# Earlier neighbour searches, a last layer in two parts, and inverse norms spread by GpSimd in a ConvNeXt block with a window graph layer

### What does this kernel compute?

```python
h = conv7x7_depthwise(x) + conv_b                   # 24 channels
h = layernorm_over_channels(h)
h = gelu(h @ w1 + b1) @ w2 + b2                     # 24 -> 96 -> 24
x = h * layer_scale + x                             # residual sum

y = (fc1(x) + fc1_b) * fc1_s + fc1_t                # 1x1, 24 -> 24
nodes = windows_of_8x8(y)                           # 49 windows of 64 nodes
xn = nodes / norm(nodes)
idx = top_k(-(sq - 2 * xn @ xn.T + sq.T), 9)        # the nearest nodes, the node itself among them
feat = concat([x_i, nodes[idx] - x_i])
h = max_over_neighbours(gelu((feat @ ew + eb) * es + et))    # 48 -> 48
out = (fc2(h) + fc2_b) * fc2_s + fc2_t + x          # 1x1, 48 -> 24
```

### Which lines change?

Three things. In the stage of the strips VectorE searches a unit's distances ahead of the point's residual sum and other work, not behind it. GpSimd does the spreading of the inverse norms itself, right after its power, and VectorE's copy of that work goes. The last strip's last layer is formed in two parts, each with its own sum and store: four of its seven windows in bank 0 ahead of the last unit's own term, the other three in bank 1 at the end.

```diff
@@ -69,7 +70,6 @@
 MLP_AT = {(1, 1): ("fc1", 0), (2, 1): ("norm", 0), (3, 0): ("fc1", 1), (4, 0): ("turn", 0), (4, 1): ("norm", 1),
           (5, 0): ("project", 0), (5, 1): ("resa", 0), (6, 0): ("resb", 0), (6, 1): ("turn", 1), (7, 0): ("project", 1),
           (7, 1): ("resa", 1), (8, 0): ("resb", 1)}
-MLP_SPREAD_AT = {(4, 0): 0, (6, 0): 1}
 MLP_DIST_AT = {(5, 0): 0, (5, 1): 1, (6, 1): 2}
 
 SLOT_OP = {}
@@ -99,6 +99,10 @@
 def found(n):
 
     return 4 * n + 2 * windows(n)
+
+
+LAST = NSTRIP - 1
+EARLY = 4
 
 
 def last_unit(st):
...
@@ -250,9 +254,9 @@
                     sp.dma_start(idxb[NN * v:NN * v + NN, k].rearrange("p i n q k -> p (i n q k)"), spread
                                  ).then_inc(idx_in[k], 16)
 
-            def store(st):
-                sp.wait_ge(s["fin_done"], st + 1)
-                sp.dma_start(out[:, L * st:L * st + L], x1[:, L * st:L * st + L]).then_inc(s["out_done"], 16)
+            def store(st, at, count):
+                sp.wait_ge(s["fin_done"], count)
+                sp.dma_start(out[:, at], x1[:, at]).then_inc(s["out_done"], 16)
 
             load_channels(0, CB // 2, half_in)
             load_channels(CB // 2, CB, conv_in[0])
@@ -269,9 +273,10 @@
                     pass_idx(n + 3)
                 op, st = SLOT_OP.get(n - 1, (None, 0))
                 if op == "fc2":
-                    store(st)
-            store(NSTRIP - 1)
-            sp.wait_ge(s["out_done"], 16 * NSTRIP)
+                    store(st, slice(L * st, L * st + L), st + 1)
+            store(LAST, slice(L * LAST, L * LAST + NN * EARLY), LAST + 1)
+            store(LAST, slice(L * LAST + NN * EARLY, PIX), LAST + 2)
+            sp.wait_ge(s["out_done"], 16 * (NSTRIP + 1))
 
         @block.gpsimd
         def _(pool):
...
@@ -333,8 +339,15 @@
 
             def inv_norm(st):
                 pool.wait_ge(s["nv_done"], st + 1)
-                at_least(pool, s["rne_done"], st)
+                at_least(pool, s["rn_mm"], st)
                 nc.gpsimd.tensor_tensor(rn[:, :], nv[:, :], mhalf[0:KP, :], ALU.pow).then_inc(s["rn_done"], 1)
+                pool.wait_ge(s["rn_done"], st + 1)
+                nc.gpsimd.tensor_tensor(hsq[:, :], hsq[:, :], rn[:, :], ALU.mult).then_inc(s["hrn_done"], 1)
+                nc.gpsimd.tensor_copy(rne[:, :, :, 0:C].rearrange("p w g c -> p (w g) c"),
+                                      rn[:, :].unsqueeze(2).broadcast_to([KP, NCH * IMGS, C]))
+                pool.wait_ge(s["hrn_done"], st + 1)
+                nc.gpsimd.tensor_tensor(rne[:, :, :, C].rearrange("p w g -> p (w g)"), hsq[:, :], rn[:, :], ALU.mult
+                                        ).then_inc(s["rne_done"], 1)
 
             def unit_nodes(st):
                 pool.wait_ge(s["rnt_done"], st + 1)
...
@@ -591,28 +604,23 @@
             def norms(st, bk):
 
                 dve.wait_ge(s["norm_mm"], st + 1)
-                at_least(dve, s["rn_done"], st)
+                at_least(dve, s["rne_done"], st)
                 nc.vector.tensor_scalar(nv[:, :], bank[0:KP, bk, 0:NCH * IMGS], 1e-24, None, ALU.max)
                 nc.vector.tensor_scalar(hsq[:, :], bank[0:KP, bk, 0:NCH * IMGS], -0.5, None, ALU.mult
                                         ).then_inc(s["nv_done"], 1)
 
-            def spread_norm(st):
-
-                dve.wait_ge(s["rn_done"], st + 1)
-                dve.wait_ge(s["nv_done"], st + 1)
-                at_least(dve, s["rn_mm"], st)
-                nc.vector.tensor_tensor(hsq[:, :], hsq[:, :], rn[:, :], ALU.mult).then_inc(s["hrn_done"], 1)
-                nc.vector.tensor_copy(rne[:, :, :, 0:C].rearrange("p w g c -> p (w g) c"),
-                                      rn[:, :].unsqueeze(2).broadcast_to([KP, NCH * IMGS, C]))
-                dve.wait_ge(s["hrn_done"], st + 1)
-                nc.vector.tensor_tensor(rne[:, :, :, C].rearrange("p w g -> p (w g)"), hsq[:, :], rn[:, :], ALU.mult
-                                        ).then_inc(s["rne_done"], 1)
-
             def final(st, bk):
 
                 dve.wait_ge(s["fc2_mm"], st + 1)
                 at = slice(L * st, L * st + L)
                 nc.vector.scalar_tensor_tensor(x1[:, at], bank[:, bk, 0:L], c2[:, 0:1], x1[:, at],
+                                               ALU.add, ALU.add).then_inc(s["fin_done"], 1)
+
+            def final_of_last(bk, a, b, part):
+
+                dve.wait_ge(s["fc2_mm"], LAST + 1 + part)
+                at = slice(L * LAST + a, L * LAST + b)
+                nc.vector.scalar_tensor_tensor(x1[:, at], bank[:, bk, a:b], c2[:, 0:1], x1[:, at],
                                                ALU.add, ALU.add).then_inc(s["fin_done"], 1)
...
@@ -671,20 +679,17 @@
             take_turned(1)
             dve.wait_ge(s["xres_in"], 16)
             dve.wait_ge(s["pool_set"], 1)
-            dve.wait_ge(s["rne_set"], 1)
             for m in range(NSTRIP + 1):
                 normalise(m + 3)
                 for point in range(2):
-                    if (m, point) in MLP_SPREAD_AT:
-                        spread_norm(MLP_SPREAD_AT[m, point])
+                    if (m, point) in MLP_DIST_AT:
+                        top8(MLP_DIST_AT[m, point])
+                        find8(MLP_DIST_AT[m, point])
                     prepare(*MLP_AT.get((m, point), (None, 0)))
                     if point == 0 and m:
                         residual(m - 1)
                     if point == 0:
                         take_turned(m + 2)
-                    if (m, point) in MLP_DIST_AT:
-                        top8(MLP_DIST_AT[m, point])
-                        find8(MLP_DIST_AT[m, point])
             prepare(*MLP_AT[NSTRIP + 1, 0])
             dve.wait_ge(s["act_set"], 2)
             one_hot(0)
@@ -695,15 +700,13 @@
                 prepare(*SLOT_OP.get(n, (None, 0)))
                 if n + 1 < NU:
                     one_hot(n + 1)
-                op, st = SLOT_OP.get(n - 1, (None, 0))
-                if op == "norm":
-                    spread_norm(st)
                 if n + 3 < NU:
                     top8(n + 3)
                     find8(n + 3)
+            final_of_last(MISC, 0, NN * EARLY, 0)
             best(NU - 1, 0)
             best(NU - 1, 1)
-            prepare("fc2", NSTRIP - 1)
+            final_of_last(LAST_BANK, NN * EARLY, L, 1)
 
         @block.tensor
         def _(pe):
...
@@ -815,17 +818,22 @@
                                   skip_group_check=True)
                 last.then_inc(s["self_mm"], 1)
 
+            def last_layer(st, bk, a, b):
+
+                for q in range(2):
+                    for odd in range(2):
+                        first = a + (NSTRIP * st + a + odd) % 2
+                        if first >= b:
+                            continue
+                        to = bank[64 * q:64 * q + 64, bk, 0:L].rearrange("p (w i) -> p w i", i=NN)
+                        last = mm(to[:, first:b:2, :], f2[0:GR, odd].rearrange("p i c -> p (i c)"),
+                                  og[0:GR, q, NSTRIP * st + first:NSTRIP * st + b:2, :],
+                                  start=odd == 0 or b - a == 1, stop=True, skip_group_check=True)
+                last.then_inc(s["fc2_mm"], 1)
+
             def fc2(st, bk):
                 pe.wait_ge(s["og_done"], 2 * (last_unit(st) + 1))
-                for q in range(2):
-                    for odd in range(2):
-                        first = (NSTRIP * st + odd) % 2
-                        count = (NSTRIP - first + 1) // 2
-                        to = bank[64 * q:64 * q + 64, bk, 0:L].rearrange("p (w i) -> p w i", i=NN)
-                        last = mm(to[:, first:NSTRIP:2, :], f2[0:GR, odd].rearrange("p i c -> p (i c)"),
-                                  og[0:GR, q, NSTRIP * st + first:NSTRIP * st + NSTRIP:2, :],
-                                  start=odd == 0, stop=True, skip_group_check=True)
-                last.then_inc(s["fc2_mm"], 1)
+                last_layer(st, bk, 0, NSTRIP)
 
             def prepare(op, st):
                 if op is None:
...
@@ -990,6 +998,10 @@
                 if n in SLOT_OP:
                     pe.wait_ge(s["idx_done"], found(min(n + 2, NU - 1)))
                     prepare(*SLOT_OP[n])
+                if n + 1 == NU:
+                    wait_read(LATER[-2])
+                    pe.wait_ge(s["og_done"], 2 * (n - 1))
+                    last_layer(LAST, MISC, 0, EARLY)
                 own(n)
                 if n + 2 < NU:
                     take_off(n + 2, 0)
@@ -1001,7 +1013,8 @@
                 if n + 2 < NU:
                     take_off(n + 2, 1)
                 gather(n, 1)
-            prepare("fc2", NSTRIP - 1)
+            pe.wait_ge(s["og_done"], 2 * NU)
+            last_layer(LAST, LAST_BANK, EARLY, NSTRIP)
 
 
 def kernel(**inputs):
```

More of the change, by code:

```diff
@@ L51 @@
 MISC = 0
+LAST_BANK = 1
 SELF_AT = 2 * O
@@ L284, in _ @@
             pool.wait_ge(s["mhalf_set"], 1)
+            pool.wait_ge(s["rne_set"], 1)
             def add_squares(k):
```

### Where does the old version spend its time?

How to read it: one execution, slowest core, us unless ns; L and a number is a source line. 1 busy time by engine, 2 the same in 40 slices (tenths; PEclk the granted TensorE clock), 3 DMA queues, 4 the chain that set the end, 5 groups by cost and what they waited for, 6 DMA issues and landing times.

```text
span 206.3 us, 6373 instructions; the slowest of 8 cores (201.1 to 206.3 us)
## 1 busy us (share of the span) xinstructions
PE 181.1 (88%) x2526; PEld 101.3 (49%) x2526; DVE 148.8 (72%) x460; ACT 117.3 (57%) x218; POOL 52.3 (25%) x49
## 2 busy tenths in 40 slices
PE   1469999999698999999999979999999999898743
PEld 1369544545254365564556445645564545444311
DVE  0317875333744099999998886999899999978681
ACT  2103457796242468766686865657865756574640
POOL 8205800238030024324301403506041300000000
PEclk9999999999755599999999987999999999999995
DMA  5999500000044113444435343434334235454401
GB/s 144 284 313 325 200 3 0 2 3 2 21 129 125 38 35 76 110 110 98 103 106 148 106 110 105 103 104 109 94 90 118 85 87 151 103 150 107 140 3 44
DMA packets 13070, 21.58 MB, mean 105 GB/s; under 512 B 7728, under 2 KB 8752, under 8 KB 12784
## 3 DMA queue, kind: packets, MB, share of 16 engines
q1 hardware_dynamic: 13040, 21.17, 37.8%
HBM read 19.36 MB, written 1.81 MB: 103 GB/s over the span
## 4 chain that ended last, share of the span: by engine, by line
PE 56%; DMA 21%; DVE 12%; issue 5%; ACT 2%; SPq 1%; DVEq 0%; ACTq 0%
PE bank L940 9%; DMA idxb<-idx_d 9%; PE bank L926 9%; DMA idx_d<-idx 7%; DMA cw<-in_conv 5%; PE bank L743 5%; PE bank L724 5%; DVE idx L637 4%; PE bank L754 4%; PE bank L788 3%; PE bank L860 3%; PE bank L951 3%; DVE t L630 3%; PE bank L812 3%; PE bank L794 2%
## 5 line engine op out<-in xcount | busy, mean ns | idle before, releaser
L940 PE MATMUL bank<-hot,pb 64*64 64x512 bf16 x588 | 44.1, 390 | 0.7 <-PE bank L926 0.4
L337 POOL TENSOR_TENSOR rn<-nv,mhalf 112x16 f32<-112x16 f32 x7 | 22.3, 3180 | 55.0 <-DVE hsq L596 55.0
L655 DVE TENSOR_REDUCE cw<-cv 112x128 f32<-112x1152 f32 (+1 forms) x26 | 32.5, 1293 | 0.5 <-ACT cv L474 0.5
L474 ACT ACTIVATE cv<-bank 112x1024 f32<-112x1024 f32 (+1 forms) x26 | 25.9, 995 | 11.7 <-PE bank L940 10.9
L926 PE MATMUL bank<-yb,wo 32*64 32x512 f32 x392 | 29.6, 651 | 2.0 <-ACT ge L474 1.1
L655 DVE TENSOR_REDUCE cw<-ge 112x128 f32<-112x1152 f32 x24 | 31.1, 1338 | 0.0
L474 ACT ACTIVATE ge<-bank 112x1024 f32<-112x1024 f32 x24 | 24.5, 1027 | 9.1 <-PE bank L940 8.0
L630 DVE MAX8 t<-bank 128x8 f32<-128x64 f32 x98 | 15.3, 219 | 13.5 <-PE bank L860 13.2
L646 DVE TENSOR_SCALAR hot<-idxb,par 128x2048 bf16<-128x2048 uint16 (+1 forms) x25 | 19.1, 763 | 7.0 <-DMA idxb<-idx_d 7.0
L940 PEld LDWEIGHTS bank<-hot,pb 64*64 64x64 bf16 x588 | 18.0, 107 | 8.1 <-issue 2.5
L448 ACT CAST pb<-bank 128x192 bf16<-128x192 f32 (+1 forms) x25 | 8.0, 320 | 24.1 <-PE bank L914 22.5
(11 more groups left out here) (96 smaller groups left out, 250.2 us busy)
## 6 DMA issues: line engine op xcount, KB each, us to landing
idxb<-idx_d SPq DMA_DIRECT2D x49, 256.0 KB, 4.1
xr<-in_xres SPq DMA_DIRECT2D x1, 1568.0 KB, 19.5
out<-x SPq DMA_DIRECT2D x7, 224.0 KB, 3.9
cw<-in_conv SPq DMA_DIRECT2D x4, 352.0 KB, 9.7
cw<-in_conv SPq DMA_DIRECT2D x1, 1408.0 KB, 10.3
cw<-in_conv SPq DMA_DIRECT2D x2, 704.0 KB, 12.8
par<-in_params SPq DMA_DIRECT2D x1, 473.0 KB, 15.8
idx_d<-idx SPq DMA_DIRECT2D x24, 8.0 KB, 2.7
```

Of the source, the lines that this page charges most:

```text
L337: nc.gpsimd.tensor_tensor(rn[:, :], nv[:, :], mhalf[0:KP, :], ALU.pow).then_inc(s["rn_done"], 1)
L474: nc.scalar.activation(ge[n % 2][0:GR, q, 0:V * NN, 0:NB], bank[0:GR, EB + 2 * q:EB + 2 * q + V, :].rearrange("p v (i k) -> p (v i) k", k=NB),
L655: nc.vector.tensor_reduce(og[0:GR, q, 2 * n:2 * n + V, :].rearrange("p w i -> p (w i)"), ge[n % 2][0:GR, q, 0:V * NN, :], AX, ALU.max).the ...
L940: last = mm(bank[half:half + NN, EB + 2 * q + v, :], pb[rows, n % NPB, part, q, i, :], hot[rows, n % 2, i, :, q, :], start=False, stop=par ...
```

### What were the times without the change?

| what | value |
|---|---|
| time, median of 3 runs | 206.2 us (206.11 to 207.66) |
| profiled execution, its own time | 208.12 us |
| its span, slowest core | 206.3 us (cores from 201.1 to 206.3) |
| busy: PE, DVE, ACT, POOL | 181.1, 148.8, 117.3, 52.3 us |
| chain that ended last, by engine | PE 56%, DMA 21%, DVE 12%, issue 5% |
| idle time of PE ahead of L801, ended by DVE's index search L637, from 90 to 200 us | 2.2 us in 4 |
| granted clock of PE, 46 to 51, 53.5 to 58, 58 to 67, 67 to 72, 72 to 94 us | 1.00, 0.60, 0.50, 0.55, 1.00 |
| search of unit 0 by DVE (L630, L637) | from 51.72 to 53.27 us |
| spread by DVE, medians of L605 and L608, and one L604 | 353, 181 and 170 ns |
| idle time of PE ahead of the last unit's own term (L926), ended by ACT's gelu | 1.05 us, to 197.06 us |

### What happened to the run time?

Change in run time: -3.0%.

The kernel after takes 201.28 us, median of four runs (199.23 to 203.98), against 206.3 us before; the ratio is 0.9698, 95% interval 0.9657 to 0.9739, so about 6.2 us less. The forecast was 198.0 us. In the profiled executions the span fell from 206.3 to 197.4 us on the slowest core, and on the mean of the eight cores from 203.9 to 195.9 us. That pair of executions lies further apart than the medians do.

What follows compares the result with a forecast made beforehand. TensorE was taken as the limit, through a 2.16 us wait and the half clock behind it. Gains of 2.1 + 5 + 1.35 + 1 = 9.5 us, less 1.3, gave 198.0 us, range 194.5 to 202.5.

Steps and rivals of the forecast that it cites:

- The idle time of TensorE: Start of the neighbour search in the expand/contract stage: searching unit 0 before the residual sum removes about 2.1 us of idle time.
- The clock: Behind that idle time, 54 to 70 us: half clock costs TensorE's products about 6 us, of which some 5 are kept.
- That the clock then stays up: Same expand/contract stage: no other idle time is longer than 0.6 us, so the clock was expected to stay up.
- The last layer in two parts: End of the kernel: about 1.0 of 1.77 us of products and 0.35 of the 0.68 us sum go, 1.35 us.
- The spread on GpSimd: VectorE's spread ahead of a search that TensorE awaits in about three units: moving it to GpSimd saves 1 us.
- The part given back: Later stretches in which the index transfers set the pace: 1.3 us taken off the summed gain of 9.5 us.
- The slower way out: Unit loop: TensorE waits over 2 us for transfers or spread, clock falls, 10 us lost against 8 gained, 208.5 us; slower 0.04.

### Why was the prediction right, and where it was off?

The main cause of the measured outcome is the order of the searches in the stage of the strips: TensorE no longer waits 2.16 us for a search, and its clock does not fall to half behind that wait. Done alone, this order took the kernel to 0.9807 of the time before (0.9678 to 0.9936) and brought 5.3 us of the mean span of the cores (first to last instruction, mean of eight); the two other parts alone brought 1.4 us (the last layer) and 0.7 us (the spread). The three sum to 7.4 us, and the whole change brought 7.5 us of mean span on another chip, beside the kernel before (204.5 to 197.0 us). In time it measured 0.9698 in one set of runs and 0.9596 in another, that is 6.2 and 8.5 us, on both sides of the 8.2 us forecast.

- **The idle time of TensorE** (forecast: 2.1 us go, since the search no longer waits behind the residual sum). Right. The products that had waited (the masks of unit 1's distances) start at 52.05 us, right behind the work before them, where TensorE stood 2.16 us.
- **The clock** (forecast: this idle time is why it falls to half from 54 to 70 us, and some 5 of the 6 us that this costs are kept). The mechanism is shown: with the order left as it was and the idle time filled with useless products, the products behind it took 1.10 instead of 1.70 us, the stage from unit 0's to unit 3's distances 18.4 instead of 22.3 us, and the kernel 0.9825 of its time (0.9752 to 0.9898). How long the clock stays down is less fixed than forecast: in three executions with the old order it fell behind this wait on all 24 cores and stayed at half to 68 to 72 us on 23, but on one it was back at 1.00 by 57 us and the stage took 17.5 us.
- **That the clock then stays up** (forecast: no other idle time in that stage is longer than 0.6 us). This step failed. On seven of eight cores it fell again at about 56 to 61 us, behind one or more of three idle places of 0.5 us (on two cores behind the first alone), and the stage took 16.4 us on the mean. With one useless product in each of these three places all eight cores kept the full clock and took 14.27 us. So 5.9 us were won in the stage, not 7.1 (2.1 and 5), and 2.1 us were left. The Trainium skill, "TensorE: Matmul & The Clock Gate", section "What's actually happening", says that the gate has two rates, 1.2 and 2.4 GHz, and that what sets them runs free of a kernel's start, so that one kernel can measure differently from run to run. The traces agree on the rates: every record of the granted clock is 0.50 or 1.00. The same program kept the full clock on core 4 (192.9 us) and lost it on core 5 (196.8 us) in one execution, and core 0 lost it in that one and kept it in another.
- **The last layer in two parts** (forecast: 1.35 us, from rows of 1.77 us for the last products and 0.68 for their sum). Right in size: from the last products to the end 3.13 us in place of 4.40, and alone 0.9894 of the time (0.985 to 0.9939). The first four windows went into time in which TensorE waited for the gelu. But the 1.77 us was a reading at half clock. On the four cores before whose last products ran at the full clock they took 0.98 us, and the end 4.1 us: there the two parts bring 1.0 us, and on the cores at half clock up to 1.8. Four of eight cores ended at less than the full clock before and one after; why isn't shown.
- **The spread on GpSimd** (forecast: 1 us, where TensorE waits for a search behind VectorE's spread). Alone 0.9968 (0.9915 to 1.0021), which shows neither the 1 us nor its absence; the mean span of the cores fell by 0.7 us (202.6 against 203.3). The wait named did shrink by the 1 us: ahead of the turned norms TensorE waited 2.0 us for searches before, 1.0 with the spread alone, and 0.6 and 0.9 in two executions of the whole change. But all its waits for searches in the unit loop stayed at 3.5 us with the spread alone, and were 2.4 and 4.3 in the two executions after, so that the loop kept this gain is not shown. VectorE's waits for index transfers rose from 6.1 to 7.8 us with the spread alone; that its freed time went there isn't shown. GpSimd was in time, as forecast: in the kernel after 0.50 us for the copy and 0.22 for each product, done 1 us and 3.7 us ahead of TensorE's use for the first and the fourth strip. The Trainium skill, "GPSIMD Engine Reference", section "Engine selection", puts one-input elementwise work there at about line rate and two-input work at about twice VectorE's time. Measured were 0.50 against 0.35 us for the copy, which lost more than that, and 0.22 against 0.18 for the product of 16 elements, which lost less.
- **The part given back** (forecast: 1.3 us to later stretches in which the index transfers set the pace). This stays open. The unit loop took 128.5 us before, 127.3 and 129.6 in two executions after, and 130.0 with the clock held up besides; the mean span of one kernel's undisturbed runs differs by more than the 1.3 us (202.2 to 205.1 us for the kernel before). VectorE's waits for index transfers were 6.1, 7.3, 9.7 and 12.4 us, TensorE's for searches 3.5, 2.4, 4.3 and 4.4. The loop follows the second: a fit over the 32 cores of four executions gives 124.7 us, plus TensorE's waits for searches, plus 0.35 us for each us at half clock, within 0.6 us on every core. Holding the clock up won 1.9 us in the stage and nothing that the time (0.9591 beside 0.9596) or the mean span (196.8 beside 197.0 us) shows; where it went is not shown.
- **The slower way out** (forecast: the clock falls in the unit loop, 208.5 us). It did not come: in the kernel after, the granted clock of the loop is 0.99 to 1.00 on all cores. Its sum was also slightly off: 10 us lost and 8 gained from 206.2 us make 208.2.

That the total came so close is in part luck. The stage gave 1.2 us less than the 7.1 forecast; in the first pair of executions the loop made up for it, 1.2 us shorter where the forecast, with 1.0 gained and 1.3 given back, had it 0.3 longer, and that shortening is smaller than what one kernel's mean span differs by from run to run.

### What carries over to other kernels?

An idle time of TensorE can cost more in slower products behind it than its own length (with products put into the 2.16 us, and the wait as long as before, the stage took 3.8 us less): compare the durations of the same products ahead of and behind a gap before pricing it. In an in-order queue, put the step that frees a buffer for the bottleneck ahead of a step that waits for a later product. Before taking work off an engine, see whether the waits that it causes elsewhere go or only move: with the spread alone 1 us of them went in one place, and their sum stayed. Look up the clock of a row before pricing it: products of 1.77 us at half clock were 0.98 us at the full one.

### What did the runs show of the hardware?

- Idle places of about 0.5 us, with short dependent products between them, were enough for the clock to fall on seven of eight cores, on two of them the first place alone, and filling them kept it up on all eight. Which cores fell differed between executions: one of eight kept the clock in one, two in the other.
- Products of no use in 1.56 us of waiting made a kernel of 206 us about 3.6 us faster (2.1 to 5.1), or 2.8 us on the mean span of the cores.
- Cores of one execution, with the same program, the same amounts of data and the full clock, differed by up to 5.0 us in the unit loop (126.4 and 131.4 us), along with TensorE's waits for searches (1.6 and 6.6) and VectorE's waits for index transfers (3.7 and 10.6). Late transfers alone did not do it: 13.0 and 4.6 us of them stood beside loops of 127.6 and 126.6 us.
